# A recurrence with attention and experts laid beside its steps: one tile of causal attention in front instead of two

## The chip, the cores and the metric

The kernel runs on one core of a Trainium2 chip. The metric is device time in microseconds (us), the median of three runs. One more execution was profiled: its instructions are what the trace shows. The engines are PE (matmul), ACT (scalar functions), DVE (vector), POOL (GpSimd) and SP (which only starts transfers here). Each works through its own instructions in the order written; between engines there are semaphores.

## The reference

The input x is 4 batches of 512 tokens with 128 features (B=4, S=512). Four layers are added to x in turn:

1. a transformer block with self-attention over 512 tokens, cross-attention to 77 context tokens and a feed-forward part;
2. a causal attention with 16 heads of 64 (8 pairs of heads) on normed q and k, then a norm, eight dense experts (128 to 512 to 128) mixed by a softmax gate, and a norm;
3. a recurrence (GRU with attention to the context) over the 512 tokens, one step after the other;
4. experts that pick their tokens.

The recurrence, and what feeds it:

```
h = layernorm(x); q, k, v = h Wq, h Wk, h Wv;  q, k = l2norm(q) q_scale, l2norm(k) k_scale
out = softmax(10 q k^T, causal) v Wo;  h = layernorm(out);  gate = softmax(h gate_w + gate_b)
x = x + layernorm(sum_e gate_e (gelu(h w1_e + b1_e) w2_e + b2_e))
for t in 0..511:                      # on layernorm(x), token t of each batch
    attn = softmax(enc . (h W)); context = attn . enc
    z, r = sigmoid(...), sigmoid(...); cand = tanh(xh + r * hh)
    h = z * h + (1 - z) * cand        # out[t] = h, added to x
```

Step t of the recurrence needs token t alone. Layer 2 is causal, so the first 128 tokens of each batch can pass through it before the others.

## The kernel before

The 512 tokens of a batch are four tiles of 128. Layer 1 is done for all of them. Of layer 2, `first_causal` (L459) does the attention of the first two tiles, `layer_norm` and `gating` their norm and gates (HEAD = 2 tiles a batch), and `first_experts` (L1037) the experts of the first tile. All this stands in front. Then `recurrence` (L1419) runs its 512 steps, and beside them, on the same engines, the rest of layer 2: for group g (tile g of all four batches) the attention, the gating, the experts and the norms, so that token 128 g is ready at step 128 g. Group 1 has only experts and norms there, groups 2 and 3 everything.

**Order in a step.** Each engine's loop over t has the step's own instructions, and places where work from beside is put in:
- PE: own input products (L1774), `before_scores(t-1)`, a mask product, the wait for the new state, score products (L1785), state products (L1789), `after_own(t)`, row totals (L1795), gate products (L1593). Where nothing is put in, fill products keep PE busy. `before_scores(t-1)` thus runs at the end of step t-1, after its gate products and before its state scan.
- ACT: exponential (L1933), `after_exp(t)`, reset tanh (L1937), update tanh (L1939), candidate tanh (L1941), a small factor (L1943), `after_candidate(t)`.
- DVE: `before_maximum(t)`, negative maximum (L2181), copies and transpositions, `before_gates(t)`, the gates' sums (L2192 to L2197), gate scan (L2201), transpositions of the update tanh (L2203) and of the candidate (L2205), state scan (L2212), which writes the new state.
- POOL: half the state (L2014), a copy to the history, `after_history(t)`, then the product of update tanh and half state (L2020), which the state scan waits for.

**Units.** Attention of a group is 32 units: 8 pairs of heads times 4 batches. Unit n begins at step ATTENTION[g] + 3 n, and each of its stages has a fixed distance from there: `units_at(t, first)` gives the unit that is in stage `first` at step t. Stages before: project 0 (PE, `before_scores`), squares and values 1 (ACT), norms 2 (POOL), rows 3 (DVE), `turn_qk` 3 (PE, `after_own`), scores 4 (PE), maxima and exponentials 5 and 6, `scale_probs` 6 and 7 (POOL), `turn_probs` on PE (`after_own`) and `take_turned` on ACT (`after_exp`) 7 and 8, `values` 8 (PE, `before_scores`), out 9, add 10. A unit has g+1 key tiles. The turned probabilities lie in `probs_t`, one buffer for each of the two heads; `take_turned` (L1876) writes it and waits until the value products of the unit before have read it (`s_val` is raised once a unit):

```
act.wait_ge(s_apt, 2 * m + j + 1)
wait_positive(act, s_val, m)
```

**Experts.** A group's experts are 32 chunks, one a step, from EXPERTS[g] on. **Weights.** SP loads a pair's weights into one of two buffers when the pair before last has been projected out (`load_pair`), and an expert's into one of three.

Before, attention of group 2 begins at step 36, its experts at 150, attention of group 3 at 186, its experts at 300; the last work beside the steps is at about step 353.

Of the kernel before, what the change touches and what calls it, by code (L numbers as in the profile page):

```python
# [8 lines left out]
ALU = mybir.AluOpType  # L9
# [6 lines left out]
P = 128  # L16
B = 4
# [12 lines left out]
HEAD = 2  # L30
# [428 lines left out]
def first_causal(nc, name, h_cols, y, wqkv, wo, ident, masks, norm, q_scale, kc, vc):  # L459

    U = 2 * 4
    PAIRS = B // 2
    LAST = NP * PAIRS - 1

    def batch(bb, n):
        return 2 * bb + n // 2

    def tile(n):
        return 1 - n % 2

    def place(n):
        return slice((n // 2 * 2 + tile(n)) * P, (n // 2 * 2 + tile(n) + 1) * P)

    def keys(n):
        return (tile(n) + 1) * P

    def tokens(bb):
        return h_cols.rearrange("p (b s) -> p b s", s=S)[:, 2 * bb:2 * bb + 2, 0:2 * P]

    with ExitStack() as ctx:  # L480
# [11 lines left out]
        probs, probs_t = sb("probs", [P, 4, 2 * P]), sb("probs_t", [P, 4, 2, P])  # L492
# [16 lines left out]
        @block.sync  # L509
        def _(sp):  # L510
            for pair in range(NP):
                wait_positive(sp, s_pv, pair * PAIRS)
                sp.dma_start(w_sb[:], wqkv[pair]).then_inc(s_w, 16)
                wait_positive(sp, s_wd, pair * PAIRS)
                sp.dma_start(wo_sb[:], wo[pair]).then_inc(s_wo, 16)

        @block.tensor
        def _(pe):
            def project_qk(it):
                pair, bb = divmod(it, PAIRS)  # L520
                wait_positive(pe, s_w, pair * 16 + 16)
                wait_positive(pe, s_exp, it * U - 2)
                pe.matmul(sc[0][:], w_sb[:, 0, :], tokens(bb), start=True, stop=True).then_inc(s_pq, 1)
                pe.matmul(sc[1][:], w_sb[:, 1, :], tokens(bb), start=True, stop=True).then_inc(s_pk, 1)

            def project_v(it):
                bb = it % PAIRS
                wait_positive(pe, s_ve, it)
                for kt in range(4):
                    last = pe.matmul(vb[:, kt * P:(kt + 1) * P], tokens(bb)[:, kt // 2, kt % 2 * P:(kt % 2 + 1) * P], w_sb[:, 2, :],  # L530
                                     start=True, stop=True)
# [12 lines left out]
            def project_out(it):  # L544
                wait_positive(pe, s_oe, it + 1)
                wait_positive(pe, s_wo, it // PAIRS * 16 + 16)
# [4 lines left out]
            def scores(it, n):  # L551
                pair, bb = divmod(it, PAIRS)
                for j in range(2):
# [7 lines left out]
                    pe.matmul(sc[u % 4][:, 0:keys(n)], q_sb[half, place(n)], kc[half, pair, batch(bb, n), 0:keys(n)], start=True, stop=False)  # L561
                for j in range(2):
                    pe.matmul(sc[(2 * n + j) % 4][:, keys(n) - P:keys(n)], masks[0], masks[1], start=False, stop=True).then_inc(s_sc, 1)

            def turn_probs(it, n):
                for j in range(2):
# [3 lines left out]
                    for kt in range(tile(n) + 1):  # L570
                        last = pe.transpose(pt[j][:, kt * P:(kt + 1) * P], probs[:, u % 4, kt * P:(kt + 1) * P], ident)
                    last.then_inc(s_pt, 1)

            def values(it, n):
                pair, bb = divmod(it, PAIRS)
# [4 lines left out]
                for kt in range(tile(n) + 1):  # L580
                    for j in range(2):
                        half = slice(HD * j, HD * j + HD)
                        last = pe.matmul(ot[half, place(n)], vc[:, pair, batch(bb, n), kt, half], probs_t[:, (2 * n + j) % 4, kt, :],
                                         start=kt == 0, stop=kt == tile(n), tile_position=(0, HD * j))
# [28 lines left out]
        def _(act):  # L613
# [16 lines left out]
            def exponentials(it, u):  # L630
                wait_positive(act, s_max, it * U + u + 1)
                act.activation(probs[:, u % 4, 0:keys(u // 2)], sc[u % 4][:, 0:keys(u // 2)], ACT.Exp,
                               bias=negmax[:, u:u + 1], accum_out=total[:, u:u + 1]).then_inc(s_exp, 1)

            def take_turned(it, u):
                wait_positive(act, s_pt, it * U + u + 1)
                tiles = tile(u // 2) + 1
                act.activation(probs_t[:, u % 4, 0:tiles, :], pt[u % 2][:, 0:tiles * P].rearrange("p (t q) -> p t q", q=P),
                               ACT.Copy).then_inc(s_pte, 1)

            def take_v(it):
                pair, bb = divmod(it, PAIRS)
                wait_positive(act, s_pv, it + 1)
                for b in range(2):
                    last = act.activation(vc[:, pair, 2 * bb + b, 0:2, :], vb[:, b * 2 * P:(b + 1) * 2 * P].rearrange("p (t d) -> p t d", d=P),
                                          ACT.Copy)
                last.then_inc(s_ve, 1)
# [27 lines left out]
        def _(dve):  # L675
            def maximum(it, u):
                wait_positive(dve, s_sc, it * U + u + 1)
                dve.tensor_reduce(negmax[:, u:u + 1], sc[u % 4][:, 0:keys(u // 2)], axis=AX.X, op=ALU.max,
                                  negate=True).then_inc(s_max, 1)

            def normalise(it, u):
# [3 lines left out]
                row = probs[:, u % 4, 0:keys(u // 2)]  # L685
                dve.tensor_scalar(row, row, rtotal[:, u:u + 1], None, ALU.mult).then_inc(s_pn, 1)

            def scale_qk(it):
                pair, bb = divmod(it, PAIRS)
                wait_positive(dve, s_rn, it * 2 + 1)  # L690
                dve.scalar_tensor_tensor(out=q_sb[:], in0=sc[0][:], scalar=qk_gain[0][:, pair:pair + 1], in1=rnorm[:, 0, :],
                                         op0=ALU.mult, op1=ALU.mult).then_inc(s_qe, 1)
                wait_positive(dve, s_rn, it * 2 + 2)
                dve.scalar_tensor_tensor(out=kc[:, pair, 2 * bb:2 * bb + 2, 0:2 * P], in0=sc[1][:].rearrange("p (b s) -> p b s", b=2),
                                         scalar=qk_gain[1][:, pair:pair + 1], in1=rnorm[:, 1, :].rearrange("p (b s) -> p b s", b=2),
                                         op0=ALU.mult, op1=ALU.mult).then_inc(s_ke, 1)

            def add_out(it):
                bb = it % PAIRS
                wait_positive(dve, s_wd, it + 1)  # L700
                wait_positive(dve, s_y, it + 1 - PAIRS)
                out = y[:].rearrange("p (b t) d -> p b t d", t=NT)[:, 2 * bb:2 * bb + 2, 0:2, :]
# [1779 lines left out]
```

## Time and profile before

| | us |
|---|---|
| median of three runs | 3364.2 (3364.2 to 3368.83) |
| the profiled execution | 3363.27 |
| its span in the trace | 3361.4 |
| causal attention in front | 819.7 to 1088.6 |
| its norm and gates | 1088.8 to 1109.7 |
| experts in front, norms, tables | to about 1200 |
| recurrence, 512 state scans | 1201.0 to 3160.4 |
| last layer | to 3361.4 |

Over the whole span PE is busy 85%, DVE 67%, ACT 52%, POOL 26%; the mean granted clock of PE is 0.957. Such shares say little here, for in the recurrence the engines take turns: what counts is who waits for whom inside a step. A "busy" share is the time covered by instructions of an engine; the granted clock is 1.00 at 2.4 GHz and 0.50 at 1.2 GHz.

### The profile page before, as it was taken

What the parts mean: (1) busy time and instruction counts of PE and PEld (TensorE: products, weight loads), DVE (VectorE), ACT (ScalarE), POOL (GpSimd) and SP (SyncE); (2) the same over time, 40 slices, a digit from 0 to 9 for tenths busy, and PEclk for the clock granted to TensorE, in tenths of its full rate; (3) what the DMA queues carried; (4) which work ended last, traced back from release to release, by engine and by line L of the source; (5) the groups of instructions that cost most, each with busy time, mean ns of one, the idle gap of its engine ahead of it and who ended that gap; (6) DMA issues with size and microseconds to landing.
All of it is one profiled execution on the core that took longest, in us unless ns stands there. A gap on an engine that the chain in (4) does not pass through costs nothing. (4 is left out here: it accounts for less than half of the span.)

```text
span 3361.4 us, 133312 instructions
## 1 busy us (share of the span) xinstructions
PE 2856.2 (85%) x55016; PEld 1893.8 (56%) x55016; DVE 2243.9 (67%) x8546; ACT 1754.7 (52%) x5759; POOL 869.2 (26%) x2198
## 2 busy tenths in 40 slices
PE   5999999777998889888889989998997777777678
PEld 3666666554554556455556656665654444444478
DVE  5666666754455178777777877777776666666665
ACT  3666666433665356566656666665753333333222
POOL 0000000220000045555535466663542111111000
PEclk9999999988888889999999999999999999999889
DMA  4000000000000110000000000000000000000011
GB/s 132 4 4 7 5 4 4 1 10 4 10 8 7 51 40 22 7 10 10 26 3 22 22 7 10 10 26 4 28 10 3 4 4 3 4 4 3 2 32 32
DMA packets 33342, 50.42 MB, mean 15 GB/s; under 512 B 5150, under 2 KB 20456, under 8 KB 32616
## 3 DMA queue, kind: packets, MB, share of 16 engines
q1 hardware_dynamic: 31976, 39.44, 3.8%
q8 instruction: 434, 7.11, 0.9%
q0 software_dynamic: 768, 2.52, 0.3%
q14 instruction: 164, 1.34, 0.1%
HBM read 38.38 MB, written 3.57 MB: 12 GB/s over the span
## 5 line engine op out<-in xcount | busy, mean ns | idle before, releaser
L1937 ACT ACTIVATE gru_th_r<-gru_pre_r 128x32 f32<-128x32 f32 x512 | 118.9, 232 | 465.2 <-DVE gru_pre_r L2192 465.1
L1933 ACT ACTIVATE gru_p<-gru_ps_sg,gru_negmax 128x78 f32<-128x78 f32 x512 | 167.4, 327 | 362.8 <-DVE gru_negmax L2181 357.5
L2020 POOL TENSOR_TENSOR gru_terms<-gru_th_z_t,gru_terms 128x4 f32<-128x4 f32 x512 | 104.0, 203 | 896.2 <-DVE gru_th_z_t L2203 896.2
L2014 POOL TENSOR_SCALAR gru_terms<-gru_states 128x4 f32<-128x4 f32 x512 | 116.1, 227 | 686.8 <-DVE gru_states L2177 478.6
L1785 PE MATMUL gru_ps_sg<-score_w,gru_states 128*4 128x78 f32 x4096 | 164.2, 232 | 128.7 <-DVE gru_states L2212 128.3
L1593 PE MATMUL gru_ps_sg<-ctx_gate_w,gru_p_t 128*4 128x64 f32 x12288 | 266.9, 220 | 0.0
L342 ACT ACTIVATE self_probs<-self_sc,self_negmax 128x512 f32<-128x512 f32 x256 | 174.4, 685 | 166.1 <-DVE self_negmax L396 166.1
L1588 PE MATMUL gru_ps_tz<-gru_fill 128*128 128x256 bf16 x1448 | 234.5, 277 | 0.0
L2181 DVE TENSOR_REDUCE gru_negmax<-gru_ps_sg 128x1 f32<-128x78 f32 x512 | 122.0, 238 | 144.3 <-PE gru_ps_sg L1785 138.3
L2192 DVE SCALAR_TENSOR_TENSOR gru_pre_r<-gru_ps_sg,gru_rtotal,gru_own 128x32 f32<-128x32 f32 x512 | 127.4, 249 | 134.8 <-PE gru_ps_sg L1593 128.0
L2185 DVE STREAM_TRANSPOSE gru_p_t<-gru_p 128x96 f32<-128x96 f32 x512 | 142.6, 279 | 111.9 <-ACT gru_p L1933 111.7
L1789 PE MATMUL gru_ps_own<-late,gru_states 128*4 128x128 f32 x4096 | 206.4, 273 | 0.0
L1795 PE MATMUL gru_ps_tz<-gru_total,late 128*4 128x2 f32 x4096 | 108.9, 166 | 110.3 <-ACT gru_p L1933 100.8
L1593 PEld LDWEIGHTS gru_ps_sg<-ctx_gate_w,gru_p_t 128*4 128x4 f32 x12288 | 171.9, 86 | 38.2
L396 DVE TENSOR_REDUCE self_negmax<-self_sc 128x1 f32<-128x512 f32 x256 | 167.2, 684 | 31.8 <-PE self_sc L245 31.8
L1774 PE MATMUL gru_ps_own<-late,x_t 128*4 128x96 f32 x4096 | 183.9, 246 | 3.8 <-DVE late L2174 3.8
L1989 POOL TENSOR_SCALAR bg_probs<-bg_probs,bg_arsum 128x384 f32<-128x384 f32 (+1 forms) x128 | 181.4, 1417 | 13.2
L1593 PE MATMUL gru_ps_tz<-ctx_gate_w,gru_p_t 128*4 128x32 f32 x12288 | 184.2, 193 | 0.0
L1785 PEld LDWEIGHTS gru_ps_sg<-score_w,gru_states 128*4 128x4 f32 x4096 | 57.4, 85 | 215.6 <-DVE gru_states L2212 207.7
L1795 PEld LDWEIGHTS gru_ps_tz<-gru_total,late 128*4 128x4 f32 x4096 | 56.5, 84 | 212.2 <-ACT gru_p L1933 198.5
L1588 PEld LDWEIGHTS gru_ps_tz<-gru_fill 128*128 128x128 bf16 x1448 | 125.2, 98 | 73.5 <-issue 49.9
L2201 DVE TENSOR_TENSOR_SCAN gru_c_in<-gru_th_r,gru_own 128x64 f32<-128x64 f32 x512 | 153.1, 299 | 1.3 <-ACT gru_th_r L1937 1.2
(385 smaller groups left out, 7452.2 us busy)
## 6 DMA issues: line engine op xcount, KB each, us to landing
bg_w<-in_moe_w SPq DMA_DIRECT2D x48, 256.0 KB, 3.3
moe_w<-in_moe_w SPq DMA_DIRECT2D x16, 256.0 KB, 2.9
picked_w_sb<-in_ec_w SPq DMA_DIRECT2D x16, 256.0 KB, 2.9
bg_wa<-in_wqkv SPq DMA_DIRECT2D x16, 192.0 KB, 2.3
cross_scratch<-ctab_raw SPq DMA_DIRECT2D x16, 154.0 KB
late<-in_late SPq DMA_DIRECT2D x1, 2397.5 KB
cross_outs<-cross_scratch POOLq DMA_DIRECT2D x4, 576.0 KB, 6.2
self_w_sb<-in_wqkv SPq DMA_DIRECT2D x8, 192.0 KB, 2.3
```

What stands on the lines that cost most here:

```text
L342: act.activation(probs[:, u % 4, 0:keys(u // 2)], sc[u % 4][:, 0:keys(u // 2)], ACT.Exp, bias=negmax[:, u:u + 1], accum_out=total[:, u:u + ...
L396: dve.tensor_reduce(negmax[:, u:u + 1], sc[u % 4][:, 0:keys(u // 2)], axis=AX.X, op=ALU.max, negate=True).then_inc(s_max, 1)
L1588: pe.matmul(bank[:, 2 * P:2 * P + n], fill[:, 0:P], fill[:, 0:n], start=True, stop=True)
L1593: last = pe.matmul(bank[32 * c:32 * c + B, 0:hi - lo], p_t[:, 32 * k:32 * k + B], gate_w[:, k, 96 * c + lo:96 * c + hi], start=k == 0, sto ...
L1774: pe.matmul(ps_own[32 * c:32 * c + B, 0:96], x_t[:, B * t:B * (t + 1)], x_w[:, c, :], start=True, stop=False, tile_position=(0, 32 * c), s ...
L1785: last = pe.matmul(ps_s[32 * b:32 * b + B, 0:CTX + 1], state(t), score_w[:, b, 0:CTX + 1], start=False, stop=True, tile_position=(0, 32 * ...
L1789: last = pe.matmul(ps_own[32 * c:32 * c + B, 0:P], state(t), h_w[:, c, :], start=False, stop=True, tile_position=(0, 32 * c), skip_group_c ...
L1795: last = pe.matmul(ps_t[32 * c:32 * c + B, 0:2], spread, total[:], start=True, stop=True, tile_position=(0, 32 * c))
L1933: act.activation(p[:, 0:CTX + 1], ps_s[:, 0:CTX + 1], ACT.Exp, bias=negmax[:, 0:1], accum_out=total[:, 0:1])\
L1989: pool.tensor_scalar(row, row, arsum[:, j:j + 1], None, ALU.mult).then_inc(s_apn, 1)
L2185: dve.transpose(p_t[:], p[:]).then_inc(s_pt, 1)
L2201: dve.tensor_tensor_scan(c_in[:], th_r[:], own[:, 192:256], 0.0, ALU.mult, ALU.add).then_inc(s_cin, 1)
```

## The change

HEAD becomes 1: in front, attention, norm and gates are done for one tile of each batch. `first_causal` has 8 iterations (a pair, all four batches) instead of 16 (a pair, two batches), each with 8 units of 128 queries by 128 keys, where four of the eight had 256 keys. Group 1's attention and gating move beside the recurrence. Units of groups 1 and 2 begin every second step (PACE), with a table of stages of their own; group 3 keeps its pace of three and its stages. The gates' products use another PSUM bank and run while the first experts' chunks do; gain and shift of a norm stand in one step. In a step, POOL computes the negative and the plain state at its start, and the scan does h' = (1-z)(cand - h) + h; the product L2020 is gone.

With the new table, group 1 has attention from step 0, gating from 72, experts from 77; group 2 attention from 114, gating 186, experts 191; group 3 attention 225, gating 328, experts 333, its norm's rows at 382.

```diff
-HEAD = 2
+HEAD = 1
...
 def first_causal(...):
-    U = 2 * 4
-    PAIRS = B // 2
-    LAST = NP * PAIRS - 1
+    U = 2 * B
+    LAST = NP - 1
+    tokens = h_cols.rearrange("p (b s) -> p b s", s=S)[:, :, 0:P]
...
-                    for kt in range(tile(n) + 1):
-                        last = pe.transpose(pt[j][:, kt * P:(kt + 1) * P], probs[:, u % 4, kt * P:(kt + 1) * P], ident)
-                    last.then_inc(s_pt, 1)
+                    pe.transpose(pt[j][:, 0:P], probs[:, u % 4, :], ident).then_inc(s_pt, 1)
...
 def recurrence(...):
-        EXPERTS, ATTENTION, GATING = {1: 0}, {}, {}
-        for g in (2, 3):
-            ATTENTION[g] = EXPERTS[g - 1] + C + 4
-            GATING[g] = ATTENTION[g] + 3 * U + 8
-            EXPERTS[g] = GATING[g] + 10
+        PACE = {1: 2, 2: 2, 3: 3}
+        ATTENTION, GATING, EXPERTS = {1: 0}, {}, {}
+        for g in (1, 2, 3):
+            if g > 1:
+                ATTENTION[g] = EXPERTS[g - 1] + C + (5 if PACE[g] == 2 else 2)
+            GATING[g] = ATTENTION[g] + PACE[g] * (U - 1) + 10
+            EXPERTS[g] = GATING[g] + 5
+
+        STAGES = {2: {"project": 0, "squares": 1, "scales": 1, "rows": 2, "turn": 2, "scores": 3, "max0": 4, "exp0": 4, "max1": 5, "exp1": 5,
+                      "scale0": 5, "scale1": 6, "probs0": 6, "probs1": 7, "values": 8, "out": 9, "add": 10},
+                  3: {"project": 0, "squares": 1, "scales": 2, "rows": 3, "turn": 3, "scores": 4, "max0": 5, "exp0": 5, "max1": 6, "exp1": 6,
+                      "scale0": 6, "scale1": 7, "probs0": 7, "probs1": 8, "values": 8, "out": 9, "add": 10}}
...
-                n, rest = divmod(t - at - first, 3)
+                n, rest = divmod(t - at - STAGES[PACE[g]][stage], PACE[g])
...
+            for g in range(NT - 1):
+                for m in range(g * NP, (g + 1) * NP):
+                    load_pair(m)
+                for m in range(g * E, (g + 1) * E):
+                    load_expert(m)
...
             def turn_qk(g, n, m):
                 pe.wait_ge(s_rows, m + 1)
-                wait_positive(pe, s_apte, 2 * (m - 2) + 2)
+                if PACE[g] == 2:
+                    wait_positive(pe, s_add, m - 3)
+                else:
+                    wait_positive(pe, s_apte, 2 * (m - 2) + 2)
+                    wait_positive(pe, s_xt, turned)
...
             def values(g, n, m):
                 pe.wait_ge(s_apte, 2 * m + 2)
                 pe.wait_ge(s_av, m + 1)
                 wait_positive(pe, s_add, m)
-                wait_positive(pe, s_xt, g - 2 if n < XT_UNIT else g - 1)
+                if PACE[g] == 2:
+                    pe.wait_ge(s_aq, min(m + 4, g * U))
...
             def after_exp(t):
...
-                for j in range(2):
-                    for g, n, m in units_at(t, 7 + j):
-                        take_turned(g, n, m, j)
+                for g, n, m in units_at(t, "probs0"):
+                    take_turned(g, n, m, 0)
+                for g, n, m in units_at(t, "exp1"):
+                    if PACE[g] == 2:
+                        exponentials(g, n, m, 1)
+                for g, n, m in units_at(t, "probs1"):
+                    if PACE[g] == 3:
+                        take_turned(g, n, m, 1)
...
             def after_candidate(t):
...
+                for g, n, m in units_at(t, "probs1"):
+                    if PACE[g] == 2:
+                        take_turned(g, n, m, 1)
+                for g, n, m in units_at(t, "exp0"):
+                    exponentials(g, n, m, 0)
...
             for t in range(S):
                 pool.wait_ge(s_h, t + 1)
-                pool.tensor_scalar(h_half, state(t), 0.5, None, ALU.mult).then_inc(s_half, 1)
+                pool.tensor_tensor(terms[:, 0:3 * B].rearrange("p (b k) -> p b k", k=3)[:, :, 1:3],
+                                   state(t).rearrange("p (b a) -> p b a", a=1).broadcast_to([P, B, 2]),
+                                   signs[:].rearrange("p (b k) -> p b k", k=2), ALU.mult).then_inc(s_olds, 1)
                 if t:
                     pool.tensor_copy(history[:, (t - 1) * B:t * B], state(t)).then_inc(s_hist, 1)
                 after_history(t)
-                pool.wait_ge(s_tz, t + 1)
-                pool.wait_ge(s_half, t + 1)
-                pool.tensor_tensor(terms[:, 2:3 * B:3], th_z_t[:, 0:B], h_half, ALU.mult).then_inc(s_tzh, 1)
...
             def scale_rows(g, n, m):
                 dve.wait_ge(s_rn, 2 * m + 2)
+                dve.wait_ge(s_av, m + 1)
...
                 dve.wait_ge(s_onez, t + 1)
-                dve.wait_ge(s_tzh, t + 1)
+                dve.wait_ge(s_olds, t + 1)
```

## Rows read from the trace of the kernel before

**Rows 1.** Busy time by window: window, length, PE PEld DVE ACT POOL, PEclk, DMA.

```profile
1089.00:1110.00 21.00, 11.42 (x48) 8.98 (x48) 8.63 (x39) 5.05 (x8) 0.00 (x0) 0.56 0.00 1
...
1200.00:3160.50 1960.50, 1688.92 (x46599) 1073.63 (x46595) 1439.42 (x6216) 1058.17 (x4105) 822.98 (x2152) 1.00 0.04 11
```

**Rows 2.** The same view of L2212 alone: window, length, DVE busy, count.

```profile
2566.00:3160.50 594.50, 28.91 (x158) 1.00 0.01 3
```

**Rows 3.** Timeline of a bare step: start, duration, engine, line, what.

```profile
2802.41 0.18 DVE L2212 TENSOR_TENSOR_SCAN gru_states<-gru_factors,gru_terms 128x12 f32<-128x12 f32 x1
...
2804.97 0.23 ACT L1937 ACTIVATE gru_th_r<-gru_pre_r 128x32 f32<-128x32 f32 x1 [1.24 <-DVE gru_pre_r L2192]
...
2805.84 0.20 POOL L2020 TENSOR_TENSOR gru_terms<-gru_th_z_t,gru_terms 128x4 f32<-128x4 f32 x1 [2.80 <-DVE gru_th_z_t L2203]
2806.17 0.18 DVE L2212 TENSOR_TENSOR_SCAN gru_states<-gru_factors,gru_terms 128x12 f32<-128x12 f32 x1
```

**Rows 4.** Timeline of the causal stage: first projection, first and last scores, last addition.

```profile
819.71 2.07 PE L523 MATMUL causal_sc<-h_cols,causal_w_sb 128*128 128x512 f32 x2 [4.22 <-DMA causal_w_sb<-in_wqkv]
...
828.92 0.70 PE L561 MATMUL causal_sc<-keys,causal_q_sb 64*128 64x256 f32 x4 [1.62 <-DVE keys L694]
...
1076.29 0.70 PE L561 MATMUL causal_sc<-keys,causal_q_sb 64*128 64x256 f32 x4 [0.22 <-DVE keys L694]
...
1087.86 0.69 DVE L703 TENSOR_TENSOR y<-y,causal_ot 128x512 f32<-128x512 f32 x1 [1.25 <-PE causal_ot L548]
```

**Rows 5.** Groups by line and shape, 817 to 1200: busy us, mean ns | idle before.

```profile
L632 ACT ACTIVATE causal_probs<-causal_sc,causal_negmax 128x256 f32<-128x256 f32 x64 | 29.8, 470 | 45.1 <-DVE causal_negmax L678 45.1
...
L632 ACT ACTIVATE causal_probs<-causal_sc,causal_negmax 128x128 f32<-128x128 f32 x64 | 23.2, 365 | 18.6 <-DVE causal_negmax L678 18.6
```

**Rows 6.** Source view of L2212, what its engine waited for: us, times.

```profile
  POOL gru_terms L2020: 5.3, 8
```

**Rows 7.** Timeline beside attention, groups 3 and 2: value products, projection, turned copy.

```profile
2103.39 0.88 PE L1676 MATMUL gru_bg_out<-bg_hid,values 128*64 128x128 f32 x12
...
2104.10 0.39 PE L1676 MATMUL gru_bg_out<-bg_hid,bg_v_own 128*64 128x128 f32 x4
...
2104.65 0.18 DVE L2212 TENSOR_TENSOR_SCAN gru_states<-gru_factors,gru_terms 128x12 f32<-128x12 f32 x1
...
2107.15 0.91 PE L1628 MATMUL gru_bg_in<-bg_wa,h_cols 128*128 128x384 f32 x2
...
2107.90 0.38 PE L1682 MATMUL gru_bg_out<-bg_wo,bg_o 128*128 128x128 f32 x2
...
1415.18 0.49 ACT L1881 ACTIVATE bg_hid<-gru_bg_turn 128x384 f32<-128x384 f32 x1
```

**Rows 8.** Page, DMA issues: count, KB each, us from issue to landing.

```profile
bg_wo<-in_wo SPq DMA_DIRECT2D x16, 64.0 KB, 3.2
```

**Rows 9.** Busy time by window around step 192, then the timeline after it.

```profile
1941.30:1944.80 3.50, 1.65 (x30) 0.87 (x29) 1.28 (x7) 1.70 (x9) 2.79 (x9) 0.99 0.01 2
1944.80:1948.20 3.40, 3.40 (x73) 2.34 (x65) 2.10 (x10) 3.18 (x11) 2.07 (x5) 0.50 0.02 5
...
1955.00:1958.40 3.40, 2.05 (x25) 1.28 (x25) 2.79 (x9) 1.67 (x8) 2.53 (x6) 1.00 0.00 0
...
1947.43 0.18 DVE L2212 TENSOR_TENSOR_SCAN gru_states<-gru_factors,gru_terms 128x12 f32<-128x12 f32 x1
...
1949.22 0.23 DVE L2181 TENSOR_REDUCE gru_negmax<-gru_ps_sg 128x1 f32<-128x78 f32 x1
```

**Rows 10.** Timeline: POOL's wide addition and power, and the gate scan beside each.

```profile
1375.77 1.27 POOL L1971 TENSOR_TENSOR bg_xn<-bg_xn,late 128x512 f32<-128x512 f32 x1
...
1376.40 0.79 DVE L2201 TENSOR_TENSOR_SCAN gru_c_in<-gru_th_r,gru_own 128x64 f32<-128x64 f32 x1 [0.30 <-ACT gru_th_r L1937]
...
1396.29 1.04 POOL L1959 TENSOR_TENSOR bg_rstd<-bg_var,bg_power 128x4 f32<-128x4 f32 x1
...
1396.76 0.29 DVE L2201 TENSOR_TENSOR_SCAN gru_c_in<-gru_th_r,gru_own 128x64 f32<-128x64 f32 x1
```

More of the change, by code:

```diff
@@ L560, in scores @@
                     half = slice(HD * j, HD * j + HD)
[L561 removed]
+                    pe.matmul(sc[u % 4][:, 0:P], q_sb[half, place(n)], kc[half, it, n, 0:P], start=True, stop=False)
                 for j in range(2):
[L563 removed]
+                    pe.matmul(sc[(2 * n + j) % 4][:, 0:P], masks[0], masks[1], start=False, stop=True).then_inc(s_sc, 1)
             def turn_probs(it, n):
@@ L579, in values @@
                     wait_positive(pe, s_y, it)
-                for kt in range(tile(n) + 1):
-                    for j in range(2):
-                        half = slice(HD * j, HD * j + HD)
-                        last = pe.matmul(ot[half, place(n)], vc[:, pair, batch(bb, n), kt, half], probs_t[:, (2 * n + j) % 4, kt, :],
-                                         start=kt == 0, stop=kt == tile(n), tile_position=(0, HD * j))
+                for j in range(2):
+                    half = slice(HD * j, HD * j + HD)
+                    last = pe.matmul(ot[half, place(n)], vc[:, it, n, 0, half], probs_t[:, (2 * n + j) % 4, :], start=True, stop=True,
+                                     tile_position=(0, HD * j))
                 if n == 3:
@@ L636, in take_turned @@
                 wait_positive(act, s_pt, it * U + u + 1)
-                tiles = tile(u // 2) + 1
-                act.activation(probs_t[:, u % 4, 0:tiles, :], pt[u % 2][:, 0:tiles * P].rearrange("p (t q) -> p t q", q=P),
-                               ACT.Copy).then_inc(s_pte, 1)
+                act.activation(probs_t[:, u % 4, :], pt[u % 2][:, 0:P], ACT.Copy).then_inc(s_pte, 1)
             def take_v(it):
-                pair, bb = divmod(it, PAIRS)
                 wait_positive(act, s_pv, it + 1)
[L644 to L647, printed above, removed]
+                act.activation(vc[:, it, :, 0, :], vb[:].rearrange("p (b d) -> p b d", d=P), ACT.Copy).then_inc(s_ve, 1)
             take_qk(0)
@@ L1596, in gate_products @@
                 return last
+            taken = turned = 0
             def up(g, n, m):
@@ L1713, in gate_biases @@
                 for j in range(B):
-                    last = pe.matmul(bk_turn[:, j * P:(j + 1) * P], gates_t[:, j * P:(j + 1) * P], b2, start=True, stop=True)
+                    last = pe.matmul(bk_pair[1][:, j * P:(j + 1) * P], gates_t[:, j * P:(j + 1) * P], b2, start=True, stop=True)
                 last.then_inc(s_b2, 1)
```

279 lines of the change are left out of this document (131 added, 148 removed).

## The prediction

> **What bounds the kernel now.** I read the stages first (busy time by window), then the recurrence step by step, then what sits between two state scans. The recurrence holds 1960.5 of 3361.4 us, at full clock, with no engine full (PE 1689 us) [rows 1]. It is a chain: 158 scans in 594.5 us with no other work beside them, 3.76 us a step [rows 2]. All 512 take no more than the 1960.5 us of rows 1, 35 above 512 times that, though two groups of attention and three of experts lie beside the first 353: work laid there is nearly free as long as nobody on the chain is made to wait for it. I count times in a step from the end of the scan before it ("+"). In a bare step that end is 2802.59; the reset tanh on ACT (L1937) starts at +2.38, and from there to the scan's end at 2806.35 is 1.38 us of strict chain [rows 3].
>
> **Part 1: the front stage.** The causal stage starts its scores at 828.92, does so a sixteenth time at 1076.29, and its last addition ends at 1088.55 [rows 4]. So one iteration is 247.4 / 15 = 16.49 us, in front of the first lie 9.2 us (from 819.71), behind the last start 12.3. Eight iterations stay. Each still projects 512 columns and norms them; only its eight units have one key tile, where four had two. What goes on the path of an iteration: the exponentials of the wide units go from 470 to 365 ns, two in each of two rounds [rows 5], their maxima, scalings and copies shrink alike, and each loses a transposition and two value products. One exponential's 0.1 us for each of some four such links in a round, two rounds, is 0.8; four transpositions and four value products fewer on PE at 0.12 (the pace of the value products in rows 7) are 1.0 if none is covered. Of these 1.8 I take 1.5 us an iteration (bounds 0.8 and 2.3, the scores' narrower products included). After: 9.2 + 7 x 15.0 + 10.8 = 125.0, before 268.8: **-144**, plus or minus 6. Norm and gating between 1089 and 1110 take 21 us for eight tiles [rows 1]; four tiles save under half, since the small steps of the softmax and two table loads stay: **-8** (bounds 5 and 10).
>
> **Part 2: the tanh's product.** POOL's product (L2020) ends 2806.04, 0.13 before the scan [rows 3], as the candidate's transposition does, which the scan needs too. It decides only where POOL is busy with something else: 5.3 us in 8 of 512 scans [rows 6]. **-5**; at worst 0, for the new two-row product is cheap and starts when the step does. Its ACT and DVE partners keep their place.
>
> **Part 3: group 1 goes behind, groups 1 and 2 at every second step.** 32 more units of attention and a gating run in steps that exist anyway (the last group's input was ready about 30 steps early, and still is, by one or two). Their own work fits, with one exception. Follow probs_t: one buffer for each of two heads. Unit n writes it in take_turned, head 0, at step 2n+6, in ACT's after_exp, so in front of the reset tanh. That instruction waits for s_val >= m: the value products of unit n-1. Those have stage 8, step 2(n-1)+8 = 2n+6: the same step, and in before_scores, which PE reaches only after this step's gate products. At pace 3 they ran at 3n+5, two steps before the writing at 3n+7. At pace 2 ACT stands until PE is through, and the whole chain stands behind ACT.
> Price: in such a step PE starts the next projection at +2.32 (2107.15 against a scan ending at 2104.83) and passes to the next matmul 0.75 us later [rows 7]. The products: six occupy 0.71 us and end 0.88 after their start, so four end after 0.64 [rows 7]. Done at +3.71 (group 1) and +3.95 (group 2); ACT takes up 0.04 later (an estimate from the 0.04 to 0.09 that other waits across engines take here). The copy of 384 took 0.49 [rows 7], 256 by the same slope 0.38, and the next instruction starts 0.11 before its end. L1937 starts at +4.02 and +4.37 instead of +2.37: 1.65 and 2.00 us. The first unit of a group waits for nothing, the last three have no projection before them (0.75 less): 28 x 1.65 + 3 x 0.90 + 28 x 2.00 + 3 x 1.25 = **+109** (bounds 95, if the copies overlap better, and 125).
> Smaller: in even steps DVE has the row scaling and the addition ahead of the maximum, and POOL's norms come after its scaling: 0.03 and 0.1 us a unit, **+4** (0 to 12). A weight pair is released in step 8m-1 by an output projection at about +2.7 and wanted at +2.32 of the next step, 3.4 us later; wo lands 3.2 us after an issue that itself comes 0.4 later [rows 8]: 0.3 us at 14 boundaries, **+4** (0 to 10). Gates inside the experts' steps, the norms' copies between faster units: **+4** (-3 to 10).
>
> **What the hold does to the clock.** While ACT stands and the chain then runs its 1.4 us, PE has only a mask product: idle from about +4 to +5.7 or +6. The one step of before with such a hole, behind a late product of POOL, shows it: the stretch from 1941.3 has 1.65 us of PE in 3.5, and the next, from 1944.8, runs at 0.50, the 1.2 GHz level [rows 9]. In its tail PE still worked off the scores when the state was there: the maximum L2181 started 1.61 us after the scan's end at 1947.61 [rows 9], where a bare step has 0.44; with 0.36 lost on the gate products before, that fall cost some 1.5 us. The stretch from 1955.0, with 2.05 us of PE, is at 1.00, as is what follows: not every hole tells. With holes of 1.9 I let 45 of the 62 waits lower the clock, at 1.3 us each (lighter work than the last group's): **+58**. Bounds: 0, and 136 if each costs 2.2.
> The Trainium skill, "TensorE: Matmul & The Clock Gate", section "Why this matters for your kernels", asks only that the pauses between bursts of matmuls stay short, and counts pauses like these as harmless; by that rule the sum has nothing here and would be 58 lower. Rows 9 speak against it, once.
>
> **Sum.** Against the profiled execution (3363.3; its span is 3361.4): 3363.3 - 144 - 8 - 5 + 109 + 4 + 4 + 4 + 58 = 3385. The median of the runs is 3364.2, 0.9 above, which changes nothing: **3385 us**, slower by 0.6%.
>
> **Rivals.**
> A. The hold is there, the clock stays up: 3385 - 58 = 3327, faster by 1.1%. Place: the hole in each even step of groups 1 and 2. For it: one fall and one non-fall in rows 9, and the expert and bare stretches never fell. Against: these holes are longer than the one that fell. It decides from fewer than 30 falls at 1.3 us on.
> B. No hold: the values are through before ACT asks. Then 3327 - 109 = 3218. Against it stand the step numbers; for it, that I have misread a stage.
> C. Each hole leaves the clock down for two stretches, or the even step's projection and values fall under it: +136 instead of 58, 3463. For it: the causal stage runs at 0.82 over its length, lowered again and again. Against: in the recurrence every fall was a single stretch.
> D. POOL's small power (L1982) now runs beside DVE's gate scan (L2201). A streaming POOL op held that scan: 0.79 instead of 0.29 us beside L1971. A power (L1959, 1.04 us) did not: L2201 started inside it and took 0.29 [rows 10]. If it did hold, some 0.7 us in 32 odd steps: 3407.
> By the Trainium skill, "SBUF — State Buffer", section "Who interferes with whom", a Vector instruction with two SBUF inputs contends with any GpSimd instruction that reads SBUF; read so, D would be the rule. Rows 10 show it for the wide op and not for the power.
>
> **Numbers.** Forecast 0.49 (own range 3350 to 3420), A 0.27, B 0.05, C 0.14, D 0.03, nothing of these 0.02. The range 3312 to 3448 takes A and the forecast whole and leaves B and half of C out, some 0.17. A measurement tells 0.2% (7 us) from no change. Faster: A 0.25, B 0.05, 0.02 of the forecast: 0.32. Within: 0.07. Slower: 0.61, most of it the forecast and C.
>
> **What will show it.** The profile after: causal scores start eight times, 15 us apart. In some 60 steps (of the first 75, and of 114 to 186) ACT stands idle in front of the copy of the turned probabilities (L1881 before), released by the value products, and the reset tanh follows that copy; steps alternate near 3.8 and 5.4 to 5.8 us, more where the clock is down. L2212 never waits for POOL. The granted clock falls in those two stretches and hardly between them. If the steps alternate but the clock is 1.00, A; if they don't alternate, B, and my reading of the stages is wrong; if group 1's steps are bad and bare steps differ from 3.76, the product's removal is not neutral.

## The result, and the profile after

The changed kernel took 3413.6 us (median of 4 runs, 3393.7 to 3435.3) beside 3364.4 us (3364.2 to 3368.8): ratio 1.0134, 95% interval 1.0097 to 1.0171. The forecast was 3385 us, slower by 0.6%; it is slower by 1.3%, inside the stated range. The profiled execution took 3399.5 us with a span of 3397.6.

Read the stages first. Busy time by window of the profile after (columns as in [rows 1]): attention of group 1 (70 steps), the stretch behind it, and the whole recurrence.

```profile
1052.30:1407.30 355.00, 292.84 (x6516) 176.03 (x6515) 217.12 (x930) 169.40 (x771) 156.12 (x332) 0.82 0.04 12
1407.30:1490.00 82.70, 75.88 (x1899) 48.70 (x1898) 59.91 (x262) 51.88 (x171) 33.25 (x72) 0.96 0.05 16
...
1052.50:3196.50 2144.00, 1828.56 (x47104) 1154.02 (x47103) 1487.65 (x6386) 1128.47 (x4461) 837.41 (x1835) 0.95 0.04 12
```

The recurrence's window went from 1960.5 [rows 1] to 2144.0 us, at a mean clock of 0.95 instead of 1.00. The first state scan ends 148.7 us earlier than before, so the recurrence loses more than the front saves. The front's part, from the timeline of the causal stage after (its 4th column is the line; L511 projects, L547 scores, L677 adds, as L523, L561 and L703 did in [rows 4]):

```profile
822.04 2.08 PE L511 MATMUL causal_sc<-h_cols,causal_w_sb 128*128 128x512 f32 x2 [4.50 <-DMA causal_w_sb<-in_wqkv]
...
830.81 0.49 PE L547 MATMUL causal_sc<-keys,causal_q_sb 64*128 64x128 f32 x4 [1.62 <-DVE keys L669]
...
919.97 0.49 PE L547 MATMUL causal_sc<-keys,causal_q_sb 64*128 64x128 f32 x4 [0.22 <-DVE keys L669]
...
946.46 0.69 DVE L677 TENSOR_TENSOR y<-y,causal_ot 128x512 f32<-128x512 f32 x1 [2.17 <-PE causal_ot L535]
```

The stage takes 947.15 - 822.04 = 125.1 us. The two scores shown are the first ones of iterations one and seven, so six iterations lie between them: 14.86 us each.

Now one even step of group 2, the timeline from the state scan before it to the scan that ends it:

```profile
1790.07 0.18 DVE L2216 TENSOR_TENSOR_SCAN gru_states<-gru_factors,gru_terms 128x12 f32<-128x12 f32 x1
...
1792.72 0.91 PE L1611 MATMUL gru_bg_in<-bg_wa,h_cols 128*128 128x384 f32 x2
...
1793.56 0.88 PE L1666 MATMUL gru_bg_out<-bg_hid,values 128*64 128x128 f32 x12
...
1794.55 0.49 ACT L1869 ACTIVATE bg_hid<-gru_bg_turn 128x384 f32<-128x384 f32 x1 [2.55 <-PE gru_bg_out L1666]
1794.93 0.22 ACT L1935 ACTIVATE gru_th_r<-gru_pre_r 128x32 f32<-128x32 f32 x1
...
1796.13 0.18 DVE L2216 TENSOR_TENSOR_SCAN gru_states<-gru_factors,gru_terms 128x12 f32<-128x12 f32 x1
...
1796.37 0.32 PE L1774 MATMUL gru_ps_sg<-score_w,gru_states 128*4 128x78 f32 x8 [1.79 <-DVE gru_states L2216]
```

ACT stands idle for 2.55 us in front of the copy of the turned probabilities (L1869), released by the value products (L1666). The reset tanh (L1935) follows that copy at +4.68 from the scan's end at 1790.25, the scan ends at +6.06, and PE had 1.79 us without work. Such a step, in which the reset tanh stands behind the copy's wait, is called a held step from here on. The view of waits counts them, over 1052 to 1450 (group 1) and 1575 to 1935 (group 2); columns: who waited for whom, us in total, times, longest:

```profile
ACT bg_hid L1869 <- PE gru_bg_out L1666: 74.4, 31, 3.3
```
```profile
ACT bg_hid L1869 <- PE gru_bg_out L1666: 75.8, 30, 3.4
```

These are 61 of the 62 expected. Last the clock, busy time by window inside group 1 and then inside group 2:

```profile
1140.70:1147.50 6.80, 5.11 (x119) 2.99 (x119) 3.78 (x17) 2.76 (x13) 2.04 (x6) 1.00 0.01 2
1147.50:1150.90 3.40, 3.40 (x81) 2.11 (x71) 2.49 (x11) 2.15 (x11) 2.78 (x5) 0.50 0.02 5
1150.90:1157.70 6.80, 4.93 (x110) 2.88 (x113) 3.65 (x17) 2.82 (x14) 1.82 (x5) 1.00 0.01 2
...
1707.30:1734.60 27.30, 21.69 (x506) 13.27 (x510) 17.30 (x73) 14.44 (x62) 13.27 (x26) 1.00 0.01 3
1734.60:1738.00 3.40, 3.40 (x85) 2.17 (x78) 2.29 (x10) 1.83 (x8) 2.98 (x6) 0.50 0.00 0
```

A stretch at a granted clock of 0.50 (1.2 GHz) is called a fall. In group 1 there is one in about every pair of steps, in group 2 mostly one in three pairs: 28 and 14 falls in all, 126 and 55 us. Between the two groups and behind them the clock hardly leaves 1.00.

To locate the time I took the steps between state scans and summed what each has over a bare step (3.762 us): its excess. The table gives the excess in us, from the trace of each kernel that ran; the column 226-511 holds the 286 steps behind the experts of group 2:

| kernel | all | group 1's attention (steps 1-70) | 71-115 | group 2's (116-184) | 185-225 | 226-511 | at clock 0.50, groups 1 / 2 (us) |
|---|---|---|---|---|---|---|---|
| before | 36.8 | 9.5 | 0.4 | 8.2 | 8.6 | 10.1 | 0 / 10 |
| after, first profile | 221.6 | 91.6 | 7.8 | 91.7 | 7.2 | 23.3 | 126 / 55 |
| after, second profile | 255.0 | 128.1 | 7.1 | 87.6 | 7.6 | 24.6 | 204 / 51 |
| two buffers | 64.1 | 5.6 | 6.7 | 19.5 | 7.7 | 24.7 | 0 / 3 |
| ten fills in the hole | 173.4 | 57.7 | 7.5 | 74.7 | 9.1 | 24.4 | 0 / 0 |
| three fills in the hole | 203.7 | 80.9 | 6.9 | 83.7 | 8.1 | 24.1 | 65 / 27 |
| two buffers in group 1 only | 132.1 | 5.2 | 7.8 | 87.0 | 7.7 | 24.5 | 3 / 48 |
| late copy | 61.2 | 5.3 | 7.3 | 20.3 | 7.7 | 20.6 | 3 / 5 |
| values first | 128.4 | 36.9 | 7.8 | 51.6 | 8.6 | 23.4 | 17 / 10 |
| before, without the product | 37.1 | 8.6 | 1.4 | 9.0 | 5.8 | 12.3 | 0 / 10 |

(The steps of before are numbered from its own first scan; there other background work lies in the same step numbers.)

### The profile page after: what moved, and what is told of

It is laid out like the page before. It is cut to its first block and busy times, and to the rows that moved or that the text cites. A ratio compares the mean times of both kernels' runs of the same rounds, so it can differ in the third digit from the quotient of the medians.

```text
span 3397.6 us, 132510 instructions
## 1 busy us (share of the span) xinstructions
PE 2864.2 (84%) x54702; PEld 1897.3 (56%) x54702; DVE 2216.0 (65%) x8486; ACT 1736.5 (51%) x5855; POOL 883.5 (26%) x1882
## 5 line engine op out<-in xcount | busy, mean ns | idle before, releaser
L2010 POOL TENSOR_TENSOR gru_terms<-gru_states,gru_signs 128x8 f32<-128x8 f32 x512 | 103.5, 202 | 1573.7 <-DVE gru_states L2216 1245.0
L1935 ACT ACTIVATE gru_th_r<-gru_pre_r 128x32 f32<-128x32 f32 x512 | 118.4, 231 | 398.6 <-DVE gru_pre_r L2196 398.6
L1572 PE MATMUL gru_ps_sg<-ctx_gate_w,gru_p_t 128*4 128x64 f32 x12288 | 281.1, 228 | 0.0
L1987 POOL TENSOR_SCALAR bg_probs<-bg_probs,bg_arsum 128x256 f32<-128x256 f32 (+2 forms) x192 | 240.5, 1253 | 19.0
L1778 PE MATMUL gru_ps_own<-late,gru_states 128*4 128x128 f32 x4096 | 216.9, 285 | 0.0
L1572 PEld LDWEIGHTS gru_ps_sg<-ctx_gate_w,gru_p_t 128*4 128x4 f32 x12288 | 181.3, 89 | 40.1
L1763 PE MATMUL gru_ps_own<-late,x_t 128*4 128x96 f32 x4096 | 191.1, 257 | 3.7 <-DVE late L2178 3.7
L1572 PE MATMUL gru_ps_tz<-ctx_gate_w,gru_p_t 128*4 128x32 f32 x12288 | 193.1, 198 | 0.2 <-issue 0.2
L1567 PE MATMUL gru_ps_tz<-gru_fill 128*128 128x256 bf16 x1166 | 191.4, 279 | 0.0
L1869 ACT ACTIVATE bg_hid<-gru_bg_turn 128x256 f32<-128x256 f32 (+2 forms) x192 | 93.5, 487 | 155.9 <-PE gru_bg_out L1666 150.2
L2187 DVE COPY gru_own<-gru_ps_own 128x128 f32<-128x128 f32 x512 | 149.1, 291 | 7.9 <-PE gru_ps_own L1778 7.3
```

Of the source, the lines that this page charges most:

```text
L1567: pe.matmul(bank[:, 2 * P:2 * P + n], fill[:, 0:P], fill[:, 0:n], start=True, stop=True)
L1572: last = pe.matmul(bank[32 * c:32 * c + B, 0:hi - lo], p_t[:, 32 * k:32 * k + B], gate_w[:, k, 96 * c + lo:96 * c + hi], start=k == 0, sto ...
L1763: pe.matmul(ps_own[32 * c:32 * c + B, 0:96], x_t[:, B * t:B * (t + 1)], x_w[:, c, :], start=True, stop=False, tile_position=(0, 32 * c), s ...
L1778: last = pe.matmul(ps_own[32 * c:32 * c + B, 0:P], state(t), h_w[:, c, :], start=False, stop=True, tile_position=(0, 32 * c), skip_group_c ...
L1987: pool.tensor_scalar(row, row, arsum[:, j:j + 1], None, ALU.mult).then_inc(s_apn, 1)
L2187: dve.tensor_copy(own[:, 0:256:2], ps_own[:, 0:P]).then_inc(s_own, 1)
```

## The experiments

Theory: the single buffer makes ACT, and with it the chain, wait for PE's tail (the hold), and the hole that this leaves on PE lowers the clock, a second cost on top. Rivals: the clock falls at this pace anyway; the clock costs nothing of its own; the value products are late for another reason. In the first four runs the kernel before took 3367.6 us, in the later ones 3368.4 and 3369.6, beside 3364.4 above; differences between medians of different sets are good to some 5 us.

**Two buffers.** The second one is the tile sq; the copy and the value products take `probs_ts[m % 2]` in groups 1 and 2 and hid in group 3.

```
-        probs_t = hid
+        probs_ts = (hid, sq)
+        TWO = (1, 2)
...
-                wait_positive(act, s_val, m)
+                wait_positive(act, s_val, m - 1 if g in TWO else m)
```

> The changed kernel with one edit: in the two attention groups of pace 2 the turned probabilities of odd units go to a second buffer (the tile sq, unused while attention runs), so that the copy at step 2n+6 waits for the value products of the unit before the last. Theory (hold plus clock): without the wait PE's tail runs beside the chain as in group 3, the steps of 5.6 to 6.1 us go back to about 3.8, and with them the stretches at the granted clock of 0.50; the profile after shows 91.6 us over 511 bare steps in group 1's attention and 91.7 in group 2's, of which 10 to 20 each should be left (weights of the output projection, norms): 3399.5 less 145 to 165, so 3235 to 3255 us. Rival 1 (the clock falls by itself at this pace, without the hold): only the holds' some 109 go and the odd steps stay at 4.1 to 4.4: 3290 to 3305. Rival 2 (the value products are late on PE's own account and the buffer only shows it): 3380 or more.

Measured: 3236.5 us (3236.0 to 3240.0), 0.9612 of the kernel before (0.9599 to 0.9625): inside the theory's range and some 50 us below that of rival 1. Its timeline of an even step of group 2:

```profile
1705.86 0.18 DVE L2218 TENSOR_TENSOR_SCAN gru_states<-gru_factors,gru_terms 128x12 f32<-128x12 f32 x1
...
1707.71 0.50 ACT L1871 ACTIVATE bg_hid<-gru_bg_turn 128x384 f32<-128x384 f32 x1
...
1708.57 0.23 ACT L1937 ACTIVATE gru_th_r<-gru_pre_r 128x32 f32<-128x32 f32 x1 [0.36 <-DVE gru_pre_r L2198]
...
1709.37 0.88 PE L1668 MATMUL gru_bg_out<-bg_sq,values 128*64 128x128 f32 x12
...
1709.78 0.18 DVE L2218 TENSOR_TENSOR_SCAN gru_states<-gru_factors,gru_terms 128x12 f32<-128x12 f32 x1
```

The copy starts 1.7 us ahead of the value products that it used to wait for, and the scan ends before they do. The window view of group 1's attention has the clock at 1.00 (in the changed kernel 0.82), with PE busy 251 of 275 us:

```profile
1049.70:1325.00 275.30, 251.34 (x6683) 152.48 (x6682) 220.78 (x952) 179.30 (x781) 156.82 (x336) 1.00 0.05 15
```

The same work at the same pace doesn't lower the clock; rival 1 is out. This version beats both kernels.

**Ten fills in the hole.** The hold stays; only PE's hole is filled.

```
+                held = t and any(PACE[g] == 2 for g, n, m in units_at(t - 1, "values"))
-                if not busy:
+                if held or not busy:
                     wait_positive(pe, s_prez, t)
-                    for i in range(6):
+                    for i in range(10 if held else 6):
```

> The changed kernel with the hold left as it is, and ten more fill products on PE (128x256 in bf16, as in bare steps) in each step that holds the reset tanh, behind the mask product, where PE otherwise stands idle for some 1.8 us. Theory (hold and clock are two terms): PE isn't idle in the holes, the granted clock stays at 1.00, the even steps stay at 5.6 (group 1) and 6.1 us (group 2), the odd ones go from 4.1 to 4.4 back to 3.76 to 3.8: 3399.5 less 40 to 65, so 3335 to 3360 us. Rival (the clock's falls have another cause, or cost nothing of their own): 3390 to 3430 as the changed kernel, or more, if the fills at half clock run past the state.

Measured: 3350.5 us (3346.4 to 3350.8), 0.9947 of before (0.9934 to 0.9961). In the timeline the fills take 1.27 us and leave a hole of 0.61 (after: 1.79):

```profile
1776.24 1.27 PE L1567 MATMUL gru_ps_tz<-gru_fill 128*128 128x256 bf16 x10
...
1778.11 0.32 PE L1775 MATMUL gru_ps_sg<-score_w,gru_states 128*4 128x78 f32 x8 [0.61 <-DVE gru_states L2217]
```

Not one fall is left in either group. Even steps are 5.67 us in group 1 and 6.08 in group 2, odd ones 3.76. So work that computes nothing makes the kernel 63 us faster (3413.6 to 3350.5), and that is the clock's share of the changed kernel's median; the other 114 (3350.5 to 3236.5) are the hold's. In the excess of groups 1 and 2 the hold is 52.1 + 55.2 = 107.3 us, and the clock 33.9 + 17.0 = 50.9 in the first profile, 1.2 us for each of 42 stretches.

**The kernel before without the tanh's product.**

```
-                pool.tensor_scalar(h_half, state(t), 0.5, None, ALU.mult).then_inc(s_half, 1)
+                pool.tensor_tensor(terms[:, 0:3 * B].rearrange("p (b k) -> p b k", k=3)[:, :, 1:3],
+                                   state(t).rearrange("p (b a) -> p b a", a=1).broadcast_to([P, B, 2]),
+                                   signs[:].rearrange("p (b k) -> p b k", k=2), ALU.mult).then_inc(s_half, 1)
...
-                pool.tensor_tensor(terms[:, 2:3 * B:3], th_z_t[:, 0:B], h_half, ALU.mult).then_inc(s_tzh, 1)
```

> The kernel before with the third part of the change alone: POOL writes the state and its negative into terms ahead of the scan and the factors take one half plus and minus the tanh's half; the tanh's product on POOL is gone from the step. Theory: the 5.3 us of waiting for POOL in 8 of 512 scans go, nothing else: 3359 us (3357 to 3363). Rival (in those 8 steps another chain ends as late, or the 8-element product costs where the 4-element one did not): within 1 us of the kernel before, 3363.5 to 3366.

Measured: 3366.2 us (3359.5 to 3369.0, 11 runs) beside 3367.6: ratio 0.9993 (0.9984 to 1.0002). That is 1.4 us less, where the theory had 5, and the interval includes no change. The sum over the steps doesn't show a gain (37.1 against 36.8), but single steps do. The fall of [rows 9] followed a step whose scan waited for POOL:

```profile
1943.31 0.18 DVE L2212 TENSOR_TENSOR_SCAN gru_states<-gru_factors,gru_terms 128x12 f32<-128x12 f32 x1 [1.48 <-POOL gru_terms L2020]
```

Without the product that step takes 3.82 us instead of 5.17, and the fall behind it is gone: with the four steps that follow it is 21.4 instead of 24.0, 2.6 less, of which 1.2 are the fall's own. All eight steps that waited for POOL before are 4.2 us shorter in sum. Against that this profile has three falls, in steps 283, 289 and 297, that the kernel before hasn't; these steps and the one behind the first are 2.2 us longer. PE's hole in front of the first one is 0.92 us in both kernels. How much of the 5 us is left over many executions stays open; the product's removal is no cost.

**The copy later, one buffer.** The first lines are of `after_exp`, the last of `after_candidate`.

```
                 for g, n, m in units_at(t, "probs0"):
-                    take_turned(g, n, m, 0)
+                    if PACE[g] == 3:
+                        take_turned(g, n, m, 0)
...
                 for g, n, m in units_at(t, "exp0"):
                     exponentials(g, n, m, 0)
+                for g, n, m in units_at(t, "probs0"):
+                    if PACE[g] == 2:
+                        take_turned(g, n, m, 0)
```

> The changed kernel with one buffer and the same wait, but the copy of head 0 in pace 2 stands behind the candidate's and the exponential's activations of the same step instead of ahead of the reset tanh. Theory (the place of the wait makes the price): nothing of the chain stands behind the wait until the next step's exponential, which starts 0.75 us after the state; the value products end at +3.7 (group 1) and +4.2 (group 2) and the copy at +4.1 and +4.6, beside a next exponential due at +4.5: group 1 has no hold, group 2 at most 0.5 us in 31 steps, and the clock stays up: 3235 to 3275 us. Rival (the late copy delays PE's transposition of head 1 in the next step, and with it the next values, so that the hold comes back one step on): 3300 or more.

Measured: 3241.6 us (3238.6 to 3245.7), 0.9628 of before. Same wait, same buffer, another place in ACT's order:

```profile
1680.46 0.88 PE L1666 MATMUL gru_bg_out<-bg_hid,values 128*64 128x128 f32 x12
1680.49 0.21 ACT L1945 ACTIVATE gru_factors<-gru_th_z_t 128x4 f32<-128x4 f32 x1
...
1681.45 0.49 ACT L1869 ACTIVATE bg_hid<-gru_bg_turn 128x384 f32<-128x384 f32 x1 [0.19 <-PE gru_bg_out L1666]
...
1682.07 0.33 ACT L1935 ACTIVATE gru_p<-gru_ps_sg,gru_negmax 128x78 f32<-128x78 f32 x1
```

The copy still waits for the value products, 0.19 us, and ends at 1681.94. The next exponential of the chain (L1935 in this kernel) needs the negative maximum, which ends at 1682.03, and starts at 1682.07: the copy doesn't hold it. The excess of both groups is that of two buffers. What cost 107 us and the clock was not the wait but what stood behind it.

**The changed kernel again**, unedited, beside the two runs that follow here.

> The changed kernel again, unedited, so that its time and its spread stand beside the others of this round. Both theories: between 3390 and 3440 us, wider apart than any kernel without the hold.

Measured: 3415.5 us (3390.9 to 3436.4, 6 runs), ratio 1.013 (1.0086 to 1.0175). The ten runs of the changed kernel lie in two clusters with nothing between them: 3390.9, 3393.7, 3397.7, 3399.5, 3399.8, and 3427.8, 3431.2, 3434.2, 3435.3, 3436.4. The profile here is of the second cluster, and shows where they differ. Its windows in group 1, and its state scans there:

```profile
1193.90:1200.70 6.80, 5.11 (x119) 2.98 (x117) 3.38 (x16) 2.41 (x12) 2.00 (x5) 1.00 0.01 2
1200.70:1210.90 10.20, 9.98 (x168) 5.88 (x168) 4.86 (x21) 3.62 (x16) 4.11 (x8) 0.50 0.01 4
1210.90:1214.40 3.50, 1.59 (x33) 0.83 (x31) 1.79 (x8) 1.99 (x11) 1.12 (x4) 0.99 0.00 0
1214.40:1217.80 3.40, 3.40 (x71) 2.19 (x63) 2.67 (x12) 2.06 (x10) 2.44 (x6) 0.50 0.01 2
```
```profile
1193.17 0.18 DVE L2216 TENSOR_TENSOR_SCAN gru_states<-gru_factors,gru_terms 128x12 f32<-128x12 f32 x1
1199.73 0.18 DVE L2216 TENSOR_TENSOR_SCAN gru_states<-gru_factors,gru_terms 128x12 f32<-128x12 f32 x1
1203.84 0.18 DVE L2216 TENSOR_TENSOR_SCAN gru_states<-gru_factors,gru_terms 128x12 f32<-128x12 f32 x1
1212.91 0.18 DVE L2216 TENSOR_TENSOR_SCAN gru_states<-gru_factors,gru_terms 128x12 f32<-128x12 f32 x1
1217.03 0.18 DVE L2216 TENSOR_TENSOR_SCAN gru_states<-gru_factors,gru_terms 128x12 f32<-128x12 f32 x1
```

Steps of 6.56, 4.11, 9.07 and 4.12 us, 23.9 together, and this repeats nearly to the end of group 1's attention: a long fall of 10.2 us and a short one of 3.4 in every four steps. With ten fills four such steps take 2 x (5.67 + 3.76) = 18.9. The fall feeds itself: under it the chain waits for a PE tail at half speed, and between two falls there is a stretch with 1.59 us of PE in 3.5, the hole, before the next one. That the one fall brings on the other is how I read it; no run took it apart. Group 1's excess is 128.1 instead of 91.6, 36.5 more, and group 2's 87.6 instead of 91.7; the two profiled executions are 31.7 us apart, the means of the clusters, 3396.3 and 3433.0, 36.6. The median of 3413.6 lies between the clusters, where no run lies: measured against the run with ten fills, the clock cost some 46 us in the one and some 82 in the other, and 63 is about their middle.

**Two buffers in group 1 only.**

```
+        TWO = (1,)
...
-                wait_positive(act, s_val, m)
+                wait_positive(act, s_val, m - 1 if g in TWO else m)
...
+                        probs_t = probs_ts[m % 2 if g in TWO else 0]
```

> The second buffer in group 1 alone; group 2 keeps one buffer and its hold. Theory (the holds of the two groups add up, each with its own falls of the clock): the steps 1 to 70 lose their 91.6 us but for 6, the steps 116 to 184 keep 85 to 92, so 3236.5 + 65 to 75 = 3302 to 3312 us, and a granted clock of 0.50 only in group 2's stretch. Rival (the hold in group 2 depends on what group 1 left behind, the phase of the clock above all): group 2's excess outside 70 to 100 us.

Measured: 3311.8 us (3306.5 to 3316.5), at the upper end of the theory's range; the excess of group 1 is 5.2 (two buffers in both: 5.6), that of group 2 is 87.0 (changed kernel: 91.7 and 87.6). The two holds add up, and group 2's doesn't need group 1's.

**Three fills in the hole.** The edit is shown against the run with ten.

```
-                    for i in range(10 if held else 6):
+                    for i in range(3 if held else 6):
```

> As the run with ten fills in each held step, but three. Theory 1 (any work that shortens the hole to about 1.5 us is enough, as the changed kernel is only just over the edge in group 2): 3350 us as with ten. Theory 2 (what counts is how long the hole is: at 1.8 us it lowers the clock, so at some 1.5 us still in group 1, whose steps have less of PE's work): between, 3360 to 3395 us, with falls left in group 1 and none in group 2. Rival (three do nothing): 3395 to 3430.

Measured: 3382.3 us (3377.2 to 3387.3), inside theory 2's range. Three fills leave a hole of 1.36 us in group 2:

```profile
1721.86 0.50 PE L1567 MATMUL gru_ps_tz<-gru_fill 128*128 128x256 bf16 x3
1723.72 0.32 PE L1775 MATMUL gru_ps_sg<-score_w,gru_states 128*4 128x78 f32 x8 [1.36 <-DVE gru_states L2217]
```

The falls don't vanish: they go from 28 to 14 in group 1 and from 14 to 8 in group 2; that none would be left in group 2 was wrong. With group 2's holes at 1.79, 1.36 and 0.61 us a smaller share of them is followed by a fall each time.

**Value products first, one buffer.** `values` is issued ahead of `project` in `before_scores` instead of behind `scores`.

```
+                for g, n, m in units_at(t, "values"):
+                    values(g, n, m)
+                    busy = True
                 for g, n, m in units_at(t, "project"):
                     project(g, n, m)
...
-                for g, n, m in units_at(t, "values"):
-                    values(g, n, m)
```

> The changed kernel with one buffer and the copy where it was, but in PE's tail of a step the value products are issued ahead of the next unit's projection (0.91 us) instead of behind it. Theory (the hold's length is the tail's: what stands ahead of the value products): the held steps get shorter by the projection's 0.8 to 0.9 us, from 5.67 to about 4.8 in group 1 and from 6.08 to about 5.2 in group 2: 62 times 0.85 is 53 us off the hold's 107 of the two profiles; PE is idle for about 0.9 us instead of 1.8, and the clock stays at 1.00: 3236.5 + 54 = 3290 us (3282 to 3300). Rival (PE's hole is the same in sum, moved into other gaps, and the clock still falls): 3310 to 3350. Rival 2 (the value products can't start earlier because of another wait of theirs): 3395 or more.

Measured: 3307.5 us (3301.4 to 3309.6), between the theory's range and the rival's. The held steps are 4.83 and 5.24 us, 0.84 shorter, as expected:

```profile
1702.92 0.88 PE L1666 MATMUL gru_bg_out<-bg_hid,values 128*64 128x128 f32 x12
...
1703.72 0.91 PE L1611 MATMUL gru_bg_in<-bg_wa,h_cols 128*128 128x384 f32 x2
...
1703.90 0.49 ACT L1869 ACTIVATE bg_hid<-gru_bg_turn 128x384 f32<-128x384 f32 x1 [1.68 <-PE gru_bg_out L1666]
...
1705.72 0.32 PE L1774 MATMUL gru_ps_sg<-score_w,gru_states 128*4 128x78 f32 x8 [0.95 <-DVE gru_states L2216]
```

The projection moved by its own 0.84 us and the hold with it. The excess of both groups is 88.5 (ten fills: 132.4), so 44 us and not 53 were gained. The expectation had no falls; the profile has three at the end of group 1's attention and two at the end of group 2's (17 and 10 us at 0.50). They stand at the last three held steps of each group, whose units have no projection beside them, so that PE's hole is 1.7 to 1.8 us there as in the changed kernel. In the other held steps, with holes of 0.83 to 1.02 us but for one of 1.30, there is no fall at all.

## Why the prediction was right in direction and 29 us short

- **Front stage** (-144, -8): 125.1 us for the causal stage, forecast 125.0; an iteration 14.86, forecast 15.0. From the stage's last addition to the end of the first scan it is 105.3 us instead of 112.7, so 7.3 less. The first scan ends 148.7 us earlier in the first profile, whose causal stage starts 2.3 us later, and 151.5 in that of the two buffers; forecast 152.
- **The product** (-5): the waits for POOL are gone, in the profile after too, and gave 4.2 us in their eight steps when the product alone was taken out, but the run's time moved by 1.4 within its noise. In the sum below it is set to nothing: +5.
- **The hold** (+109): right in place, cause and count (61 of 62). Net it cost 107.3 in the profiles, 114 between the medians. But its size came about otherwise than I worked it out. In group 2 the reset tanh starts at +4.68, forecast +4.37 (2.31 us late, not 2.00): PE gets to the value products at +3.31 where I had +3.07, and ACT starts 0.11 us behind them, where I had 0.04. Against that, the held steps also hide what the kernel with two buffers pays in the same steps: there even and odd steps of group 2 are 3.92 and 4.06, under the hold the odd ones are 3.76. So the gross price of 2.3 us is 1.8 to 1.9 net. That the two cancel was luck.
- **The clock** (+58): 50.9 us in one profile, 83.3 in the other (128.1 + 87.6 less 132.4), 63 between the medians. In the first profile that is 42 falls at 1.2 us, where I had 45 at 1.3. What I didn't have is that the cost has two values: in the second pattern a fall of 10.2 us lasts into the next held step, which then takes 9.07 us; that is rival C, in group 1 alone. The single fall in [rows 9] carried the estimate; the trace of before has three more, in steps 136, 139 and 147, with only some 0.8 us of excess each, that I left out. So that 58 comes near 63 is in part luck too. Filling holes of up to 1.79 us gave 63 us back. The Trainium skill, "TensorE: Matmul & The Clock Gate", section "Why this matters for your kernels", warns only of longer pauses between bursts of matmuls; read as saying that shorter ones are harmless, it is contradicted by the runs with fills.
- **Small terms** (+4, +4, +4): this is the mis-sized term. The kernel with two buffers, free of hold and falls, has 64.1 us of excess where before had 36.8: 27, not 12. By the table 11 more are in steps 116 to 184 (group 2's attention, where even and odd steps are 3.92 and 4.06 us) and 15 more from step 226 on. Of these, 7 to 8 are in steps 226 to 240: step 230 alone takes 7.4 us, for there the first scores of group 3 wait 1.8 us for an addition of the experts, and a fall of 10.2 us begins. Another 6 are in steps 331 to 370, beside the gating and experts of group 3; what causes them stays open. The weights, which I had at +4 (the working gives 0.2 us a boundary and so +3), made two waits of PE's projection, 1.8 us in sum, in the first profile, one of 0.2 us in that of the ten fills, and none in the others.

Sum: 3385 + 15 (small terms) + 5 (product) + 5 (hold) + 5 (clock) is 3415, beside 3413.6. The hold and the clock are taken from differences of the medians here, so that this sum comes out right is less of a proof than it looks.

Rival A's state, the hold at full clock, is that of the ten fills (3350, forecast 3327; small terms, product and hold make the difference). B's number is that of the two buffers (3236, forecast 3218; the 18 us are small terms and product). D is refuted in the profile after: the power (L1980; L1982 in the prediction) and the gate scan run side by side, and the scan takes its 0.29 us.

```profile
1789.06 1.04 POOL L1980 TENSOR_TENSOR bg_rn<-bg_ss,bg_power 128x4 f32<-128x4 f32 x1
1789.12 0.29 DVE L2205 TENSOR_TENSOR_SCAN gru_c_in<-gru_th_r,gru_own 128x64 f32<-128x64 f32 x1
```

## What to carry to other kernels

When background units are started more often, list for every single buffer the step that writes it and the step that last reads it, and on which engine the writer then waits: what counts is which instruction of the chain is queued behind that wait. A second buffer in a tile that is idle, or the waiting instruction moved behind the chain's last one on its engine, was worth 177 and 172 us here, the clock's share included. A hole that a wait tears into PE is to be priced twice, once as the wait and once for the clock; a few matmuls that compute nothing, put into the hole, tell the two apart in one run.

## What I hadn't expected of the hardware

With the same program the granted clock fell into one of two repeating patterns: in group 1 28 falls with 126 us at 1.2 GHz, or 30 with 204 us, and the ten runs lay in two clusters, 37 us apart in the mean. All other versions of the changed kernel stayed within 11 us (five or six runs each). The falls depend on the length of the hole: with holes of 1.69 (group 1) and 1.79 us (group 2) there were 42 falls in 62 held steps, with 1.25 and 1.36 us 22, with 0.49 and 0.61 us none, and with the value products first, at 0.85 and 0.95 us, none before the last three held steps of each group. But the length alone doesn't decide: a hole of 0.87 us behind group 1's attention (step 72) is followed by a fall in all eight profiles of the changed kernel and its versions but that of the two buffers, and one of 0.92 us in step 283 in one kernel and not in the other.
